# Norm between two attention layers: column sums by one full product with a tile of 1/512, and turned and spread by VectorE's 32x32 transposes

## The diff under test

The tile of ones of one column becomes `mean_w`, 128x128 of 1/512. One product of it with the added squares gives the mean square of every row, on all 128 partitions alike. VectorE transposes this 128x512 bank in blocks of 32x32, adds EPS to one value of each block (128x16), GpSimd takes the power, and VectorE's second transpose of a broadcast read lays it out over all partitions again, in `OD[:, 0]`, from where `x2_norm` reads. The bank unit `rb` is gone, which leaves layer 1's ring of two banks with an even number of units. `hold_clock` and the unread product ahead of the sums are gone in all but the last two steps; there the unread products stand elsewhere. The order of units within `step` changes on all engines.

```diff
-        one = sb("one", [P, 1])
+        mean_w = sb("mean_w", [P, P])
...
             def square_sums(b_):
                 bank = free_b(b_, "ss")
-                keep_busy(bank, 12 if static_last(b_) else 6 if static_second_last(b_) else 1)
+                if static_last(b_) or static_second_last(b_):
+                    keep_busy(bank, 12)
                 pe.wait_ge(pool_a, POOL_A.upto(b_, "sa3"))
-                for s in range(SUB):
-                    ins = pe.matmul(bank[:, s:s + 1], xres[:, 0, s * P:(s + 1) * P], one[:, 0:1], start=True, stop=True)
-                ins.then_inc(pe_b, 1)
-
-            def hold_clock(b_):
-                keep_busy(free_b(b_, "rb"), 0 if static_last(b_) else 8 if static_second_last(b_) else 3)
-
-            def y_spread(b_):
-                bank = free_b(b_, "rb")
-                if static_last(b_):
-                    keep_busy(bank, 6)
-                pe.wait_ge(pool_b, POOL_B.upto(b_, "ry"))
-                for s in range(SUB):
-                    ins = pe.transpose(bank[:, s * P:(s + 1) * P], ry[:, s:s + 1].to_broadcast([P, P]), ident[:, :])
-                ins.then_inc(pe_b, 1)
+                pe.matmul(bank[:, :], mean_w[:, :], xres[:, 0, :], start=True, stop=True).then_inc(pe_b, 1)
 
             def query1(b_, k):
                 bank = free_b(b_, "q") if k == 0 else ring_b[bank_b("q")]
                 if k == 0 and static_last(b_):
-                    keep_busy(bank, 6)
+                    keep_busy(bank, 24)
...
+            def turn_sums(b_):
+                dve.wait_ge(pe_b, PE_B.upto(b_, "ss"))
+                dve.transpose(OD[:, 0, :], ring_b[bank_b("ss")][:, :]).then_inc(dve_b, 1)
+
             def mean_y(b_):
-                dve.wait_ge(pe_b, PE_B.upto(b_, "ss"))
-                dve.tensor_scalar(msy[:, :], ring_b[bank_b("ss")][:, 0:SUB], 1.0 / D, EPS, ALU.mult, ALU.add).then_inc(dve_b, 1)
+                dve.wait_ge(dve_b, DVE_B.upto(b_, "st"))
+                dve.tensor_scalar(msy[:, :], OD[:, 0, :].rearrange("p (t r) -> p r t", r=32)[:, 0, :], EPS, None,
+                                  ALU.add).then_inc(dve_b, 1)
+
+            def spread_y(b_):
+                dve.wait_ge(pool_b, POOL_B.upto(b_, "ry"))
+                dve.transpose(OD[:, 0, :], ry[:, :].unsqueeze(2).to_broadcast([P, T // 32, 32])).then_inc(dve_b, 1)
 
             def x2_norm(b_, m):
                 if m == 0:
-                    dve.wait_ge(pe_b, PE_B.upto(b_, "rb"))
-                dve.scalar_tensor_tensor(XT[:, m, :], ybuf[:, m, :], gout_c[:, m:m + 1], ring_b[bank_b("rb")][:, :], ALU.mult,
+                    dve.wait_ge(dve_b, DVE_B.upto(b_, "rb"))
+                dve.scalar_tensor_tensor(XT[:, m, :], ybuf[:, m, :], gout_c[:, m:m + 1], OD[:, 0, :], ALU.mult,
                                          ALU.mult).then_inc(dve_b, 1)
...
@@ order on VectorE, head of the step
                 if b_ is not None:
+                    turn_sums(b_)
                     mean_y(b_)
                 if f is not None:
-                    x_normed(f, 0)
-                if b_ is not None:
-                    for n in range(2):
-                        x2_norm(b_, n)
-                if f is not None:
-                    x_normed(f, 1)
-                if b_ is not None:
+                    for n in range(3):
+                        x_normed(f, n)
+                if b_ is not None:
+                    spread_y(b_)
+                    x2_norm(b_, 0)
+                if f is not None:
+                    x_normed(f, 3)
+                if b_ is not None:
+                    x2_norm(b_, 1)
                     x2_lo(b_, 0)
                     x2_norm(b_, 2)
                     x2_lo(b_, 1)
                     x2_norm(b_, 3)
...
@@ order on TensorE, head of the step
                 if a is not None:
                     for n in range(2, 4):
                         scores_rest(a, n)
-                if b_ is not None:
-                    hold_clock(b_)
-                if a is not None:
-                    for n in range(2):
+                if f is not None:
+                    x_spread(f)
+                if a is not None:
+                    for n in range(4):
                         scores(a, 0, n)
-                if f is not None:
-                    x_spread(f)
-                if a is not None:
-                    for n in range(2, 4):
-                        scores(a, 0, n)
-                if b_ is not None:
-                    y_spread(b_)
-                if a is not None:
                     for n in range(2):
                         scores(a, 1, n)
                     values(a, 0)
...
                 if b_ is not None:
                     for n in range(4):
                         query1(b_, n)
-                if a is not None:
+                if f is not None:
                     for n in range(2):
-                        scores(a, 2, n)
-                if f is not None:
-                    query(f, 0, 0)
+                        query(f, 0, n)
```

More of the change, by code:

```diff
@@ L261, in build @@
         junk = sb("junk", [P, D], F16)
-        ss, r1, ssy, ry = (sb(n, [P, SUB]) for n in ("ss", "r1", "ssy", "ry"))
-        ms, msy = sb("ms", [P, SUB]), sb("msy", [P, SUB])
+        ss, r1 = (sb(n, [P, SUB]) for n in ("ss", "r1"))
+        ms = sb("ms", [P, SUB])
+        msy, ry = (sb(n, [P, T // 32]) for n in ("msy", "ry"))
         XT = sb("XT", [P, C, T])
@@ L544, in step @@
                 if b_ is not None:
-                    for n in range(1, 3):
-                        stack1(b_, n)
-                if f is not None:
-                    load_xt(f)
+                    stack_max1(b_)
+                    next_image1(b_)
                 if a is not None:
                     next_keys0(a)
-                if b_ is not None:
-                    stack_max1(b_)
+                    next_values0(a)
                 if f is not None:
@@ L622, in _ @@
             pool.memset(mhalf[:, :], -0.5).then_inc(const_ready, 1)
-            pool.memset(one[:, :], 1.0).then_inc(const_ready, 1)
+            pool.memset(mean_w[:, :], 1.0 / D).then_inc(const_ready, 1)
             pool.memset(inside[:, :], 1.0).then_inc(const_ready, 1)
@@ L876, in step @@
                         exps(a, 0, n)
-                    exps(a, 1, 0)
+                    for n in range(2):
+                        exps(a, 1, n)
                 if b_ is not None:
                     x2_hi(b_, 0)
-                if a is not None:
-                    exps(a, 1, 1)
+                if f is not None:
+                    for n in range(2):
+                        x_hi(f, n)
                 if b_ is not None:
@@ L884, in step @@
                 if f is not None:
-                    for n in range(2):
+                    for n in range(2, 4):
                         x_hi(f, n)
-                if a is not None:
-                    for n in range(2, 4):
-                        exps(a, 1, n)
                 if b_ is not None:
@@ L1228, in step @@
                     o_evac(a, 0)
-                if f is not None:
-                    x_normed(f, 3)
                 if b_ is not None:
                     q1_lo(b_)
-                    for n in range(5):
+                    for n in range(8):
                         maxima1(b_, n)
                 if f is not None:
-                    q_lo(f, 0)
+                    for n in range(2):
+                        q_lo(f, n)
                 if b_ is not None:
[L1238 to L1243, removed]
+                    for n in range(8, 11):
                         maxima1(b_, n)
@@ L1246, in step @@
                     o_evac(a, 1)
+                if b_ is not None:
+                    maxima1(b_, 11)
                 if f is not None:
@@ L1249, in step @@
                 if b_ is not None:
-                    for n in range(10, 12):
-                        maxima1(b_, n)
+                    maxima1(b_, 12)
                 if f is not None:
@@ L1254, in step @@
                 if b_ is not None:
-                    for n in range(12, 16):
+                    for n in range(13, 16):
                         maxima1(b_, n)
+                if f is not None:
+                    maxima(f, 2)
                 if a is not None:
@@ L1259, in step @@
                 if f is not None:
-                    for n in range(2, 5):
+                    for n in range(3, 5):
                         maxima(f, n)
@@ L1279, in step @@
                 if f is not None:
-                    maxima(f, 8)
+                    for n in range(8, 10):
+                        maxima(f, n)
                 if b_ is not None:
@@ L1283, in step @@
                 if f is not None:
-                    for n in range(9, 14):
+                    for n in range(10, 14):
                         maxima(f, n)
@@ L1293, in step @@
                     o_norm(a, 3)
+                if b_ is not None:
+                    o1_norm(b_, 0)
```

(155 more changed lines are left out.)

79 lines of the change are left out of this document (27 added, 52 removed).

## The computation

```python
def _L0_xattn_ref(query, context, context_mask, Wq, Wk, Wv, Wo, g_q, g_c, g_out):
    def rmsnorm(x, g):
        return x * jax.lax.rsqrt(jnp.mean(x * x, axis=-1, keepdims=True) + EPS) * g
    q_norm, c_norm = rmsnorm(query, g_q), rmsnorm(context, g_c)
    Q, K, V = ...                       # 16 heads of 32
    attn = softmax(Q @ K.T * scale)     # 154 keys
    out = (attn @ V).reshape(B, Tq, dm) @ Wo
    return rmsnorm(query + out, g_out)

def _L1_xattn_ref(Q, K, V, W_q, W_k, W_v, W_o, w1, b1, w2, b2):
    ctx = ...                           # the same, 8 heads of 16
    X = Q + ctx @ W_o
    return jax.nn.relu(X @ w1.T + b1) @ w2.T + b2 + X
```

## Where the time went without the edit

| | before |
|---|---|
| time, median of 3 runs | 1472.39 us |
| the profiled execution: its own time, its span | 1470.89 us, 1469.2 us |
| TensorE (PE) busy | 1409.2 us (96%) |
| VectorE (DVE) busy | 1012.2 us (69%) |
| ScalarE (ACT) busy | 635.4 us (43%) |
| GpSimd (POOL) busy | 355.7 us (24%) |
| chain that ended last | PE 80%, DVE 11%, ACT 5%, issue 3%, DMA 1% |

### Its profile

How to read it: one execution, slowest core, us unless ns; L and a number is a source line. 1 busy time by engine, 2 the same in 40 slices (tenths; PEclk the granted TensorE clock), 3 DMA queues, 4 the chain that set the end, 5 groups by cost and what they waited for, 6 DMA issues and landing times.

```text
span 1469.2 us, 25767 instructions
## 1 busy us (share of the span) xinstructions
PE 1409.2 (96%) x8042; PEld 567.1 (39%) x8042; DVE 1012.2 (69%) x1901; ACT 635.4 (43%) x1185; POOL 355.7 (24%) x315
## 2 busy tenths in 40 slices
PE   4898999999999999999999999999999999999988
PEld 3343344343434334343434434343434434342423
DVE  6737786858677686858667685858768685865544
ACT  5532635444353535444353545435253545424321
POOL 7211214132212314121221414122121413220211
PEclk9899999999999999999999999999999999999999
DMA  9664321413332320413232230323242130121000
GB/s 326 118 188 120 98 44 65 105 34 109 80 100 56 122 47 35 118 49 109 58 121 56 94 74 29 105 67 109 50 130 56 65 104 29 40 69 43 15 26 29
DMA packets 95106, 120.96 MB, mean 82 GB/s; under 512 B 18656, under 2 KB 56032, under 8 KB 95072
## 3 DMA queue, kind: packets, MB, share of 16 engines
q1 hardware_dynamic: 93200, 118.81, 28.6%
q10 hardware_dynamic: 1872, 1.72, 0.4%
HBM read 66.41 MB, written 22.22 MB: 60 GB/s over the span
## 4 chain that ended last, share of the span: by engine, by line
PE 80%; DVE 11%; ACT 5%; issue 3%; DMA 1%; SPq 0%; POOL 0%; ACTq 0%; DVEq 0%
PE pair L1457 49%; PE pair L1559 4%; PE pair L1599 3%; PE pair L1603 3%; PE pair L1615 3%; PE pair L1470 3%; PE pair L1585 3%; DVE XH L1139 3%; PE pair L1664 2%; DVE XT L1134 2%; ACT Pr L849 2%; DVE ybuf L1118 2%; PE pair L1683 1%; PE pair L1699 1%; PE pair L1703 1%
## 5 line engine op out<-in xcount | busy, mean ns | idle before, releaser
L1457 PE MATMUL pair<-XH,W 128*128 128x512 f16 x1536 | 356.0, 379 | 1.6 <-DVE XH L1189 1.1
L1088 DVE TENSOR_REDUCE mx<-pair 128x2 f32<-128x308 f32 x512 | 227.9, 468 | 63.7 <-PE pair L1559 61.6
L1457 PEld LDWEIGHTS pair<-XH,W 128*128 128x128 f16 x1536 | 149.9, 98 | 169.3 <-DVE XH L1189 2.3
L1457 PE MATMUL pair<-AO,WO 128*128 128x512 f16 x768 | 198.0, 379 | 1.0 <-POOL AO L677 0.9
L1457 PE MATMUL pair<-AT,WQ 128*128 128x512 f16 x768 | 191.6, 379 | 0.5 <-DVE mx L1088 0.5
L677 POOL TENSOR_TENSOR AO<-ybuf,AO 128x512 f16<-128x512 f32 x64 | 83.3, 1312 | 447.1 <-ACT AO L819 447.1
L805 ACT ACTIVATE Pr<-pair 128x512 f32<-128x512 f32 x256 | 139.9, 593 | 72.4 <-PE pair L1585 70.3
L684 POOL TENSOR_TENSOR xres<-xres 128x512 f32<-128x512 f32 x48 | 61.4, 1279 | 425.0 <-ACT xres L823 424.9
L1152 DVE TENSOR_REDUCE mx<-pair 128x2 f32<-128x308 f32 x256 | 113.0, 474 | 44.3 <-PE pair L1664 43.0
L1559 PE MATMUL pair<-img,Qs 128*128 128x308 f16 x512 | 134.2, 297 | 7.7 <-DVE Qs L1082 3.4
L849 ACT ACTIVATE Pr<-pair 128x512 f32<-128x512 f32 x160 | 88.3, 593 | 60.4 <-PE pair L1688 52.8
(11 more groups left out here) (177 smaller groups left out, 1955.4 us busy)
## 6 DMA issues: line engine op xcount, KB each, us to landing
Qst<-Qs SPq DMA_DIRECT2D x192, 128.0 KB, 2.5
xin<-x SPq DMA_DIRECT2D x16, 1024.0 KB, 5.5
xt_in<-xt SPq DMA_DIRECT2D x16, 1024.0 KB, 7.0
xres<-xt SPq DMA_DIRECT2D x16, 1024.0 KB, 8.9
out<-outb SPq DMA_DIRECT2D x64, 256.0 KB, 2.0
Q1st<-Q1s SPq DMA_DIRECT2D x192, 32.0 KB, 5.6
img<-stacks_d SPq DMA_DIRECT2D x12, 154.0 KB, 3.3
values_d<-Pr ACTq DMA_DIRECT2D x1, 1344.0 KB, 5.0
```

The source lines that it names most:

```text
L1088: dve.tensor_reduce(mx[:, s, 4 * m + 2 * half:4 * m + 2 * half + 2], ring_f[bank_f(f"m{n}")][:, 0:UNIT].rearrange("p (h k) -> p h k", h=2) ...
L1457: ins = pe.matmul(dst, lhs(p, c), rhs(q, c), start=c == 0 and n == 0, stop=c == chunks - 1 and n == len(PASSES) - 1)
```

## Timing with the edit

New time over old: 1.0551, so slower.

The changed kernel takes 1553.3 us (median of 4 runs, 1551.5 to 1554.33) against 1471.86 us: the ratio is 1.0551, 95% interval 1.0538 to 1.0565, so it is 81.4 us slower. The range of the forecast ended at 1464 us.

What follows compares the result with a forecast made beforehand. TensorE was taken to bound the kernel, busy 82.09 us of a step of about 83 us. From 1472.4 us, less 20 over fourteen steps, plus 1 and a little for new waits: 1454 us, range 1448 to 1464.

Steps and rivals of the forecast that it cites:

- the last chunk about a microsecond earlier than now, and the same small wait or half a microsecond more: Normed chunks from VectorE to layer 1's query products: last one about 1 us earlier, waits unchanged or 0.5 us longer.
- 2.30 us less on TensorE in each of 14 steps, 1.4 us net: TensorE's queue per normal step: 2.30 us of products and spread removed, 0.88 us full product added; 20 us over 14 steps.
- The sums and the spread of x come earlier on TensorE: TensorE's order in a step: both come earlier, as unread products and first scores no longer stand ahead; no separate size.
- About 1 us more: Last step, norm lies bare: TensorE's spread swapped for two VectorE transposes of some 0.65 us each, about 1 us more.
- The named way to the slower side: Query products wait for VectorE's whole added 2.7 us each step, less 1.4 us saved, 14 times: 1491 us; slower: 0.05.

## Looking back

### Why the prediction was wrong

- **What happened.** The change made the kernel slower by 81.4 us, to 1553.3 us, where 1454 us had been forecast. Layer 1's query products wait for their normed chunks 53.2 us instead of 5.4 us, and behind those waits TensorE runs at the lower level of its clock: six products took 2.63 us that take 1.47 us at a clock of 1.00.
- **The step that failed: "the last chunk about a microsecond earlier than now, and the same small wait or half a microsecond more".** From the start of the sums to the end of the last split it took 15.3 us where it had taken 11.8 us, so the last chunk comes 3.5 us later, and single waits of the query products reach 2.3 us. The forecast counted only what was added to VectorE's queue; what the new layout did to the norm products and to the power it put at nothing.
- **The main cause is that the factor of the norm moved from PSUM to SBUF.** The forecast took the norm products on VectorE as they were. Now both their inputs lie in SBUF, and beside GpSimd's subtractions they take up to 1.66 us instead of 0.74 us, which delays every chunk behind them. With only the spread put back into a PSUM bank, still made by VectorE's transpose, the kernel took 1500.8 us: 52.5 of the 81.4 us. The Trainium skill, "SBUF — State Buffer", section "Who interferes with whom", says that a VectorE instruction with two SBUF inputs contends with a GpSimd instruction that reads SBUF, and one with at most one, outside the 2-port modes, does not. The traces agree: 0.73 us with the factor in PSUM and 1.64 us with it in SBUF, beside the same GpSimd work of 6.32 us. That is its price in the new order of units; what the factor in SBUF would have cost in the old order, no run shows.
- **The second cause is the width of the power.** The forecast did not price it. The transposed layout gives GpSimd 16 columns instead of 4, and the power took 2.89 us instead of 1.01 us, in the chain from the sums to the chunks. With the power taken of 4 columns alone, the other twelve left out, the kernel took 1526.7 us, 26.6 us less. The second transpose came 1.0 us earlier, not 1.9 us, since VectorE was at chunks of x in the meantime; some half of the gain is shorter waits and the other half the clock. Both edits together gave 1484.1 us, so the two causes account for 69.2 of 81.4 us; they overlap by some 10 us (26.6 + 52.5 - 69.2).
- **The clock is a part of these two and no cause of its own.** Unread products put into the gaps of the changed kernel lifted the mean clock from 0.977 to 0.991 and brought back 16.4 us. With both edits it is 0.994 without any, and TensorE is busy for 27.7 us less with the same products: an estimate of what the lower level cost, beside 44.1 us of waits. The Trainium skill, "TensorE: Matmul & The Clock Gate", section "What's actually happening", describes a gate that is released by the engine's activity. The windows agree: 0.60 right behind 3 us in which TensorE was busy for 0.82 us.
- **"2.30 us less on TensorE in each of 14 steps, 1.4 us net" was the wrong sum.** The removed durations were nearly right: the four one-column products took 0.98 us, three unread ones 0.66 us, the one ahead of the sums 0.28 us (0.22 us had been taken) and the spread 0.44 us. The full product took 1.05 us where 0.88 us had been estimated. But they stood in a stretch that ScalarE's exponentials pace at 0.54 us each. From the start of the sums to the product behind the sixth score it took 5.14 us before and 5.12 us with both edits, so nothing was gained. Four unread products put into this stretch cost 0.2 us in all (1484.4 against 1484.1 us), not 12 us. In the kernel before, the unread products filled such waits: left out there, they made it 10.5 us slower, with 9.7 us of new waits for ScalarE and GpSimd and a mean clock of 0.985 instead of 0.995.
- **"The sums and the spread of x come earlier on TensorE" came true for the spread alone.** Counted from the first of the score products ahead of the sums, the spread starts after 2.69 us, where it was 3.63 us. The product of the sums starts after 1.09 us, where it was 0.83 us. Without the unit `rb` the ring of two banks has an odd number of units, 41, and the sums wait up to 0.5 us for VectorE to empty their own bank.
- **"About 1 us more" in the last step was too little.** From the start of the sums to the first query product it took 8.0 us there against 5.2 us. The two transposes took 0.72 and 0.71 us, where 0.65 us each had been assumed without a row; the 1.9 us of the wider power, which nothing hides there, was not in the sum.
- **The named way to the slower side was right in kind and too small.** It had the query products wait for VectorE's added work, 1491 us, and counted two transposes and two chunks of x. It lacked the wider power, the hold-up by GpSimd and the lower clock behind the waits.
- **Still open.** With both edits the kernel is 12.2 us slower than before. Its step takes (1412.1 - 152.1)/15 = 84.0 us against 83.25 us. In the sixth step the stretch from the first score products to the values is 0.25 us longer (the wait for the bank), and the query products take 3.36 us with their wait instead of 3.03 us; neither was removed by itself. The new order bunches x's chunks, so that GpSimd's four subtractions run back to back for 6.2 to 6.3 us on top of the splits, which had been spread before; the splits take 64.8 us in all with both edits, where they took 54.4 us. What that order costs by itself was not tried.

### What to carry to other kernels

A TensorE share of 99% (82.09 of 83 us here) proves nothing about a stretch that holds unread products: look at the engine that follows it, and count what leaves TensorE as a gain only where that engine has pauses. When an operand moves from PSUM to SBUF, look up what GpSimd does at that moment: here the instruction's own duration more than doubled, from 0.74 to 1.66 us. When a layout changes the number of columns of a small operation in a chain, price it again. When a unit leaves a ring of two banks, count the units anew.

### What the runs showed of the hardware

- GpSimd's power grew with its columns: 1.01 us for 128x4 and 2.89 us for 128x16, or (2.89 - 1.01)/12 = 0.157 us for each further column.
- VectorE's transpose of 128x512 fp32 takes 0.72 us from PSUM to SBUF, and 0.73 us when a broadcast read is written into PSUM.
- One fp32 product of 512 columns takes 1.05 us from start to start at a clock of 1.00, and four fp32 products of one column each take 0.98 us. So the two ways to sum 512 rows cost TensorE nearly the same here.
- The hold-up is mutual: GpSimd's subtraction took 1.17 us (median) in the kernel before and 1.58 us (6.32 us for four) in the bunched stretch after, in turn with VectorE instructions of 1.64 us.
